# A vision tower on one core: the MLP's norm shared with ScalarE, the final norm spread over three engines

### What is the reference?

```python
for i in range(DEPTH):                      # 4 layers, 8 heads, DIM 128, HID 256, 198 tokens
    ...                                     # attention
    y = layernorm(h, ln2_w[i], ln2_b[i])
    y = gelu(y @ fc1_w[i] + fc1_b[i], approximate=False)
    h = h + (y @ fc2_w[i] + fc2_b[i])
h = layernorm(h, norm_w, norm_b)
h = concatenate([cls_tok, h], axis=1)
...                                         # slice attention, then gate and expert
```

### What does the change do?

In the MLP, VectorE normalises two of the four tiles of a pair and makes a shift (-mean/std) from which ScalarE normalises the other two. A Gelu of one element stands ahead of the MLP's loop, an Exp of one element behind it. In the final norm ScalarE normalises all four tiles, GpSimd multiplies four tiles in one operation where there were two, VectorE adds the bias in one operation, and the steps of several pairs are interleaved. The norm's tables get memory of their own and are loaded after the patches; the copy that the weight products need stands inside the norm's loop, with TensorE's products behind it.

```diff
+            # SyncE, after the patches, ahead of the layers
+            sp.dma_start(wnorm[:, 0, :], D["norm_w_row"].to_broadcast([TT, DIM])).then_inc(n_in, 16)
...
+            sp.dma_start(bnorm[R_OUT:TT, 1, :], D["cls_tok"]).then_inc(n_in, 16)
...
             # GpSimd, final norm
-            pool.wait_ge(w_in, 16 * 20)
+            pool.wait_ge(n_in, 96)
...
-                for i in range(2):
-                    two = x1e[:, b, 2 * i:2 * i + 2, 0:DIM]
-                    last = nc.gpsimd.tensor_tensor(two, two, wnorm[:, :, :], ALU.mult)
+                four = x1e[:, b, :, 0:DIM].rearrange("p (i t) d -> p i t d", i=2)
+                nc.gpsimd.tensor_tensor(four, four, wnorm[:, :, :].unsqueeze(1).to_broadcast([TT, 2, 2, DIM]),
+                                        ALU.mult).then_inc(fin_weighted, 1)
+            def last_step(p, b, ok):
+                if ok(1):
+                    last_weight(p + 1, 1 - b)
+                if ok(3):
+                    inv_std(p + 3, 1 - b, fin_var_eps, fin_normed, fin_rstd)
...
             # VectorE, MLP
+                def normed_half(gp, p, b):
+                    dve.wait_ge(mlp_rstd, START + gp + 1)
+                    dve.wait_ge(mlp_normed_act, START + gp - 1)
+                    nc.vector.scalar_tensor_tensor(out=shift[:, b, :], in0=mv[:, b, 2:4, 0], scalar=-1.0, in1=rstd[:, b, 2:4],
+                                                   op0=ALU.mult, op1=ALU.mult).then_inc(mlp_shift, 1)
+                    dve.wait_ge(mlp_normedT, START + gp)
+                    for t in (0, 1):
+                        last = nc.vector.tensor_scalar(z[:, t, :], H[:, ds(p * 4 + t, 1), :].rearrange("p a d -> p (a d)"),
+                                                       mv[:, b, t, 0:1], rstd[:, b, t:t + 1], ALU.subtract, ALU.mult)
+                    last.then_inc(mlp_normed, 1)
...
             # VectorE, final norm
-            dve.wait_ge(w_in, 16 * 20)
+            dve.wait_ge(n_in, 96)
...
+            def last_step(p, b, ok):
+                if ok(0):
+                    last_bias(p, b)
+                if ok(3):
+                    last_meanvar(p + 3, 1 - b)
+                if ok(2):
+                    last_shift(p + 2, b)
+                if ok(3):
+                    last_eps(p + 3, 1 - b)
+                if ok(4):
+                    last_stats(p + 4, b)
...
+            with dve.Fori(0, NPAIR // 4 - 1) as r:
+                for b in (0, 1):
+                    last_step(2 * r + b, b, lambda k: True)
+            dve.wait_ge(w_in, 16 * 14)
             nc.vector.reciprocal(rtemp[:, :], rtemp[:, :])
             nc.vector.tensor_copy(bxw[:, :, :], bx[:, :].unsqueeze(2).to_broadcast([SD, SH, TT])).then_inc(w_dv, 1)
+            with dve.Fori(NPAIR // 4 - 1, NPAIR // 2 - 2) as r:
...
             # ScalarE, MLP and final norm
+                nc.scalar.activation(table[:, :], table[:, :], ACT.Gelu)
                 act.wait_ge(wb_in, 48 * L + 48)
...
+                def norm_rest(gp, p, b):
+                    act.wait_ge(mlp_shift, START + gp + 1)
+                    act.wait_ge(mlp_normedT, START + gp)
+                    for t in (2, 3):
+                        last = nc.scalar.activation(z[:, t, :], H[:, ds(p * 4 + t, 1), :].rearrange("p a d -> p (a d)"),
+                                                    ACT.Identity, bias=shift[:, b, t - 2:t - 1], scale=rstd[:, b, t:t + 1])
+                    last.then_inc(mlp_normed_act, 1)
+                norm_rest(g0, 0, 0)
                 yTb(g0)
+                norm_rest(g0 + 1, 1, 1)
                 with act.Fori(0, NPAIR // 2 - 1) as r:
                     p = 2 * r
                     for b in (0, 1):
                         gelu(g0 + p + b, b)
                         yTb(g0 + p + b + 1)
+                        norm_rest(g0 + p + b + 2, p + b + 2, b)
...
+                nc.scalar.activation(table[:, :], table[:, :], ACT.Exp)
...
+            def last_norm(p, b):
+                act.wait_ge(fin_shift, START + p + 1)
+                act.wait_ge(fin_done, START + p - 1)
+                for t in range(4):
+                    last = nc.scalar.activation(x1e[:, b, t, 0:DIM], H[:, ds(p * 4 + t, 1), :].rearrange("p a d -> p (a d)"),
+                                                ACT.Identity, bias=fshift[:, b, t:t + 1], scale=rstd[:, b, t:t + 1])
+                last.then_inc(fin_normed, 1)
...
             # TensorE
                 def trb(gp):
                     pe.wait_ge(mlp_normed, START + gp + 1)
+                    pe.wait_ge(mlp_normed_act, START + gp + 1)
...
-            pe.wait_ge(w_in, 16 * 20)
+            pe.wait_ge(w_in, 16 * 14)
             pe.wait_ge(w_dv, 1)
```

More of the change, by code:

```diff
@@ L52, in vit_slice_moe @@
         ve = sb("ve", [TT, 2, 4])
+        spare3 = sb("spare3", [1, 2])
         rstd = sb("rstd", [TT, 2, 4])
+        fshift = sb("fshift", [TT, 2, 4])
+        shift = sb("shift", [TT, 2, 2])
         half = sb("half", [TT, 4])
@@ L56, in vit_slice_moe @@
         spare2 = sb("spare2", [1, 1])
+        table = sb("table", [1, 1])
+        wnorm = sb("wnorm", [TT, 2, DIM])
+        bnorm = sb("bnorm", [TT, 2, DIM])
         tower = ExitStack()
@@ L99, in vit_slice_moe @@
         SL = SH * SM
-        wnorm = sb("wnorm", [TT, 2, DIM])
-        bnorm = sb("bnorm", [TT, 2, DIM])
         slicing = ExitStack()
@@ L238, in vit_slice_moe @@
         mlp_rstd = counter("mlp_rstd")
+        mlp_shift = counter("mlp_shift")
         mlp_normed = counter("mlp_normed")
+        mlp_normed_act = counter("mlp_normed_act")
         mlp_normedT = counter("mlp_normedT")
@@ L250, in vit_slice_moe @@
         fin_rstd = counter("fin_rstd")
+        fin_shift = counter("fin_shift")
         fin_normed = counter("fin_normed")
@@ L313, in vit_slice_moe @@
         gate_made = counter("gate_made")
+        n_in = sem("n_in")
         w_in = sem("w_in")
@@ L362, in _ @@
                                  D["patches"][ds(it * NBUF + b, 1)].rearrange("a p c t -> (a p) (c t)")).then_inc(p_in[b], 16)
+            sp.dma_start(wnorm[:, 0, :], D["norm_w_row"].to_broadcast([TT, DIM])).then_inc(n_in, 16)
+            sp.dma_start(wnorm[0:R_OUT, 1, :], D["norm_w_row"].to_broadcast([R_OUT, DIM])).then_inc(n_in, 16)
+            sp.dma_start(wnorm[R_OUT:TT, 1, :], D["zero_row"]).then_inc(n_in, 16)
+            sp.dma_start(bnorm[:, 0, :], D["norm_b_row"].to_broadcast([TT, DIM])).then_inc(n_in, 16)
+            sp.dma_start(bnorm[0:R_OUT, 1, :], D["norm_b_row"].to_broadcast([R_OUT, DIM])).then_inc(n_in, 16)
+            sp.dma_start(bnorm[R_OUT:TT, 1, :], D["cls_tok"]).then_inc(n_in, 16)
             with sp.Fori(0, LAYERS) as L:
@@ L411, in _ @@
             loads = [
[L412 to L417, removed]
                 (wx[:, :, :], D["wx"].rearrange("(h d) n -> d h n", h=SH)),
@@ L498, in _ @@
             nc.gpsimd.memset(half[:, :], -0.5)
+            nc.gpsimd.memset(table[:, :], 0.0)
             nc.gpsimd.memset(QK[:, :, :, :, :].bitcast(f32), 0.0)
@@ L509, in inv_std, with inv_std_mlp @@
                 nc.gpsimd.tensor_tensor(rstd[:, b, :], ve[:, b, :], half[:, :], ALU.pow).then_inc(s_pw, 1)
+            def inv_std_mlp(gp, b):
+                pool.wait_ge(mlp_normed_act, START + gp - 1)
+                inv_std(gp, b, mlp_var_eps, mlp_normed, mlp_rstd)
             def add_row(gp, p, s_z, row, s_out):
@@ L544, in _ @@
                 pool.wait_ge(wb_in, 48 * L + 48)
-                inv_std(g0, 0, mlp_var_eps, mlp_normed, mlp_rstd)
+                inv_std_mlp(g0, 0)
                 with pool.Fori(0, NPAIR // 2 - 1) as r:
@@ L548, in _ @@
                         p = 2 * r + b
-                        inv_std(g0 + p + 1, 1 - b, mlp_var_eps, mlp_normed, mlp_rstd)
+                        inv_std_mlp(g0 + p + 1, 1 - b)
+                        pool.wait_ge(mlp_normed_act, START + g0 + p + 1)
                         add_row(g0 + p, p, mlp_normed, fbrow, mlp_bias_in)
-                inv_std(g0 + NPAIR - 1, 1, mlp_var_eps, mlp_normed, mlp_rstd)
+                inv_std_mlp(g0 + NPAIR - 1, 1)
                 for p in (NPAIR - 2, NPAIR - 1):
+                    pool.wait_ge(mlp_normed_act, START + g0 + p + 1)
                     add_row(g0 + p, p, mlp_normed, fbrow, mlp_bias_in)
             pool.wait_ge(tower_added, START + 1 + LAYERS * NPAIR)
-            pool.wait_ge(w_in, 16 * 20)
+            pool.wait_ge(n_in, 96)
             nc.gpsimd.memset(x1e[:, :, :, DIM:DIM + 1], 1.0)
@@ L565, in last_weight @@
                 pool.wait_ge(fin_normed, START + p + 1)
-                for i in range(2):
-                    two = x1e[:, b, 2 * i:2 * i + 2, 0:DIM]
-                    last = nc.gpsimd.tensor_tensor(two, two, wnorm[:, :, :], ALU.mult)
[L569 to L577, removed]
+                four = x1e[:, b, :, 0:DIM].rearrange("p (i t) d -> p i t d", i=2)
[6 more added lines that the diff above has]
+                    inv_std(p + 3, 1 - b, fin_var_eps, fin_normed, fin_rstd)
```

(80 more changed lines are left out.)

### Where does the old version spend its time?

How to read it: one execution, slowest core, us unless ns; L and a number is a source line. 1 busy time by engine, 2 the same in 40 slices (tenths; PEclk the granted TensorE clock), 3 DMA queues, 4 the chain that set the end, 5 groups by cost and what they waited for, 6 DMA issues and landing times.

```text
span 6844.0 us, 206963 instructions
## 1 busy us (share of the span) xinstructions
PE 6347.3 (93%) x61394; PEld 5071.4 (74%) x61394; DVE 5544.4 (81%) x18001; ACT 4421.5 (65%) x9012; POOL 2350.4 (34%) x2063
## 2 busy tenths in 40 slices
PE   8899999998999999899999998999999806999989
PEld 8877777776777777677777776777777605888855
DVE  1288888887888887788888887888887797888855
ACT  2277777765777776577777765777776502555555
POOL 0022222263222223522222263222223584444432
PEclk9999999999999999999999999999999957999989
DMA  7644444302444441044444302444441000000002
GB/s 252 225 133 130 129 130 129 92 0 82 130 130 130 129 130 32 11 134 130 130 129 130 101 0 80 130 130 130 129 128 35 14 0 0 0 0 0 0 14 64
DMA packets 561048, 616.86 MB, mean 90 GB/s; under 512 B 85972, under 2 KB 511056, under 8 KB 560912
## 3 DMA queue, kind: packets, MB, share of 16 engines
q1 hardware_dynamic: 560914, 615.28, 30.2%
HBM read 394.28 MB, written 220.60 MB: 90 GB/s over the span
## 4 chain that ended last, share of the span: by engine, by line
PE 87%; DVE 4%; ACT 4%; issue 3%; DMA 0%; POOL 0%; SPq 0%; DVEq 0%; ACTq 0%; POOLq 0%
PE ps L1472 14%; PE ps L1447 13%; PE ps L1487 13%; PE ps L1624 6%; PE ps L1380 4%; PE ps L1513 4%; PE ps L1633 3%; PE ps L1528 3%; PE ps L1419 3%; PE ps L1412 3%; PE ps L1414 3%; ACT U L1253 2%; PE ps L1771 2%; PE ps L1676 2%; PE ps L1689 2%
## 5 line engine op out<-in xcount | busy, mean ns | idle before, releaser
L1178 ACT ACTIVATE U<-ps 99x396 f32<-99x396 f32 x4096 | 1992.7, 500 | 746.8 <-PE ps L1472 696.1
L728 DVE TENSOR_REDUCE mx<-ps 99x2 f32<-99x394 f32 x4096 | 2207.8, 563 | 236.6 <-PE ps L1447 206.3
L509 POOL TENSOR_TENSOR rstd<-ve,half 99x4 f32<-99x4 f32 x704 | 720.8, 1024 | 3514.0 <-DVE ve L699 2759.9
L1447 PE MATMUL ps<-QK 96*99 96x198 f32 x8192 | 1575.1, 284 | 13.5 <-DMA QK<-parts_d 9.6
L1472 PE MATMUL ps<-QK 112*99 112x198 f32 x8192 | 1572.3, 284 | 5.5 <-ACT QK L1168 3.7
L1447 PEld LDWEIGHTS ps<-QK 96*99 96x99 f32 x8192 | 1057.7, 167 | 337.7 <-issue 211.5
L1472 PEld LDWEIGHTS ps<-QK 112*99 112x99 f32 x8192 | 1039.9, 166 | 285.3 <-issue 125.4
L1487 PE MATMUL ps<-U 99*32 99x198 f32 (+1 forms) x16384 | 954.0, 338 | 0.5
L1487 PEld LDWEIGHTS ps<-U 99*32 99x32 f32 (+1 forms) x16384 | 392.0, 109 | 215.5 <-ACT U L1178 2.0
L1633 PE MATMUL ps<-w,U 128*99 128x128 f32 x4096 | 489.4, 273 | 0.0
L1633 PEld LDWEIGHTS ps<-w,U 128*99 128x99 f32 x4096 | 456.8, 166 | 1.2 <-issue 0.7
(11 more groups left out here) (175 smaller groups left out, 11075.9 us busy)
## 6 DMA issues: line engine op xcount, KB each, us to landing
parts_d<-parts SPq DMA_DIRECT2D x256, 792.0 KB, 3.3
QK<-parts_d SPq DMA_DIRECT2D x1536, 99.0 KB, 2.2
QK<-parts_d SPq DMA_DIRECT2D x3072, 49.5 KB, 2.1
U<-in_patches SPq DMA_DIRECT2D x128, 588.0 KB, 4.5
out_h<-H SPq DMA_DIRECT2D x128, 96.0 KB, 1.8
w<-in_fc_w SPq DMA_DIRECT2D x8, 128.0 KB
wqkv<-in_qkv_w SPq DMA_DIRECT2D x4, 192.0 KB
wc<-in_conv_w SPq DMA_DIRECT2D x1, 384.0 KB
```

Of the source, the lines that this page charges most:

```text
L509: nc.gpsimd.tensor_tensor(rstd[:, b, :], ve[:, b, :], half[:, :], ALU.pow).then_inc(s_pw, 1)
L728: nc.vector.reduce_max(mx[:, qt, 2 * t:2 * t + 2], bank(S_BANK + u % 2, TT, W2).rearrange("p (e m) -> p e m", e=2)[:, :, 0:VT], AX.X).then ...
L1178: nc.scalar.activation(PT[:, v, :], bank(T_BANK + v % 2, TT, W2), ACT.Exp, scale=SCALE).then_inc(probs_ready, 1)
L1447: last = nc.tensor.matmul(ps[0:TT, S_BANK + u % 2, e * NT:(e + 1) * NT], QK[0:96, b, t, 0, jj * NT + qt * TT:jj * NT + (qt + 1) * TT], QK[ ...
```

### How fast was the old version?

| what | value |
|---|---|
| time, median of 3 | 6848.75 us (6844.96 to 6854.31) |
| profiled execution, own time | 6845.76 us |
| its span, mean granted TensorE clock | 6844.0 us, 0.964 |
| busy in the span | TensorE 93%, VectorE 81%, ScalarE 65%, GpSimd 34% |
| MLP of the last layer, 5230 to 5440 us | of 210 us: TensorE 198.4, VectorE 177.4, ScalarE 130.8, GpSimd 128.7; clock 1.00 |
| final norm, 5480 to 5680 us | of 200 us: VectorE 190.6, GpSimd 169.8, TensorE 0, ScalarE 0; clock 0.50 |
| one power on GpSimd (L509) | 1024 ns in the mean |
| attention's Exp on ScalarE (L1178) | 4096 executions, no table load among them |

### What did the forecast say?

The prediction took TensorE to bound the MLP, and VectorE and GpSimd to share the final norm. Gains of 58 + 36 + 17 + 10 - 2 = 119 us gave 6730 us, between 6703 and 6762.

### Faster or slower?

Change in run time: -2.2%.

The kernel takes 6699.99 us after the change (median of 4 runs, 6697.94 to 6702.16) against 6847.84 us before: a ratio of 0.9784, 95% interval 0.9769 to 0.98, so 2.2% faster. The forecast was 6730 us with a range from 6703 us: right in direction, and 3 us outside the range.

A forecast was written before the change was run, and what follows sets the result against it.

The forecast's parts named there:

- Gain: 58 us: MLP of all four layers: the idle time ahead of TensorE's first product, 58.0 us in all, goes with the table reloads.
- the reload would go if Gelu was set ahead of the loop: MLP: ScalarE's 124 Gelu table reloads of 1.28 us go, as the attention loop, entered with Exp in place, has none.
- TensorE would keep the end in the MLP: MLP: TensorE still bounds it, while ScalarE takes on 0.82 us of norm a pair and VectorE loses 0.56 us.
- The way for the change to be slower: MLP: table still reloaded, ScalarE's 0.82 us a pair delays TensorE in 256 pairs; 210 us more, about 6998 us; chance 0.03.
- 61 us forecast after the loads' cost: Final norm and the products behind it: 36 + 17 + 10 us gained, less 2 us for early loads.
- 36 forecast: Final norm's loop: 64 pairs, each 0.57 us shorter, give 36 us.
- its start 16.4 (17): Start of the final norm: the 16.67 us until the tables had landed go, counted as 17 us.
- the weight products behind it 11.0 (10): Behind the final norm: VectorE's 10.33 us wait for the weight products goes, as TensorE makes them during the norm.
- The six early loads of the norm's tables: Early loads of the final norm's tables: they may give back 2 us of the gain.
- The 2.65 us a pair: Final norm: time a pair falls from 3.22 to 2.65 us, with VectorE at about 2.1 us plus a short shift.

### Why was the prediction right in direction and 30 us short?

**The main cause.** The kernel became 147.9 us faster. About 80 us of that come from one line, a Gelu of a single element ahead of the MLP's loop, which does away with the 124 table loads that ScalarE made inside it (four are left, ahead of the loops); with that line alone taken out, the changed kernel took 6783.41 us instead of 6699.99, or 0.99 of the kernel before instead of 0.9784. An Exp of one element behind the loop gives some 3 to 4.5 us more. Another 62 to 64 us come from the final norm: with the norm's part of the change alone the kernel took 6789.42 us, against 6851.39 for the kernel before in the same comparison, and in the trace the norm's stretches became 64 us shorter.

**The step that failed: "Gain: 58 us" for the MLP.** The prediction took the idle time that the profile showed ahead of the MLP's first product, 58.0 us, for all that the reloads cost. That the reload made TensorE wait was right, but this term was mis-sized, as the marked idle time was only a part of what the waits cost: the four MLP loops became 78.7 us shorter, and the three ways from one MLP to the next 4.5 us, 83 in all. With the Gelu and Exp of one element as the only additions to the kernel before, it already took 6765.46 us, 86 less, and its loops 877.9 us against 877.4 for the whole change. So nothing of the missing 25 us came from dividing the norm. The row wasn't all reload either: 7.2 us of idle time are left ahead of the same product after the change, at the starts of the loops, and 124 waits of 0.41 us make the other 51. So 51 us were marked, and some 80 came back.

What the row didn't show is seen from start to start. A pair without a reload takes 3.42 us from one first product to the next. Before, two pairs with one reload took 7.52 us instead of 6.85, so a reload cost 0.67 us in this stretch, where the trace marks 0.41 us of idle time. The rest has two parts. First, the first product began 2.33 us after the second products ahead of it instead of 1.75, which is 0.58 us late; about 0.17 us of that lies under the second products' recorded ends, which run past the point where the next product would have started. Secondly, the product that came after the wait took 1.59 us instead of 1.50, and the turning behind it began 1.43 us after its start instead of 1.33 to 1.34, so about 0.09 us came after the wait. The idle time holds neither.

124 times 0.67 us is 83, and the loops became 78.7 us shorter. The 4 us between them lie at the start of two loops: in the traced run of the kernel before, TensorE's granted clock rose from 0.50 (1.2 GHz) to full (2.4 GHz) one pair earlier in the second and third layer's MLP (in the mean of the loop's first 7.4 us it is 0.77 and 0.75 there, 0.50 in the first and fourth layer). The second pair's first product took 1.59 us in these two, and 3.00 us in the first and fourth layer and in all four after the change. What TensorE did before doesn't tell these layers apart: it was busy for 1.0 of the 6.6 us ahead of the second layer's loop and for 1.1 of the 6.7 us ahead of the fourth's. In two other kernels with the reload, one with and one without the divided norm, that product took 3.00 us in every layer, and the loops took 960.1 us, 82.7 more than after the change.

The 4.5 us between the layers come from the Exp behind the loop: before, ScalarE loaded a table at the start of the next attention, between TensorE's turned tiles and the copy that TensorE waited for (a load of 1.28 us from 1606.49 us on); after, it loads while the last products run. The three stretches between the MLPs take 3140.1 to 3141.2 us in the three kernels that have the Exp, and 3145.1 and 3143.9 in the two that don't, so 3 to 4.5 us; no kernel had the Exp as its only addition.

**That the reload would go if Gelu was set ahead of the loop: right**, read from the attention loop, which is entered with Exp in place and has no loads. Of 124 loads inside the loops none is left; 4 stand ahead of the loops and 4 behind them.

**That TensorE would keep the end in the MLP, with ScalarE's new work off its path: right.** In 190 us of the last layer's MLP TensorE is busy for 190 us after the change, ScalarE for 145. It follows that dividing the norm bought nothing there: without it, with the tables alone, TensorE is busy for the same 190 of 190 us, with VectorE at 175. The way for the change to be slower, the table still reloaded and ScalarE's share of the norm in TensorE's way, would have cost 210 us by the prediction; with the reload put back beside the divided norm, two pairs took 7.52 us, just as before the change. ScalarE's 0.88 us a pair for its two norms found room in its idle time.

**The final norm: 61 us forecast after the loads' cost, 64 measured.** Its loop gave 36.6 us (36 forecast, 2.62 us a pair for 2.65), its start 16.4 (17), the weight products behind it 11.0 (10). The six early loads of the norm's tables, put at 2 us, can have cost about 1 us: the first MLP begins at 1351.5 us instead of 1351.3, though a table load of 1.28 us ahead of the first layer's attention went as well, and with the norm's part alone, which keeps that load, it begins at 1352.5. With the Gelu alone taken out of the change it began at 1353.0, so such starts scatter by more than that.

The 2.65 us a pair came out nearly, but in part by luck, as the forecast named no path that makes it. It put GpSimd at 1.0 us for the power and at most 1.76 for the weights, and VectorE at about 2.1 and a short shift. GpSimd's one weight operation took 1.18 us where two had taken 1.76, and neither engine was full: in 144 us GpSimd was busy for 118.6 and VectorE for 131. Read from the timeline, a chain over three engines closes the round of two pairs. GpSimd's multiplication (from 5392.21 us) ends together with VectorE's shift (5393.41), which the forecast had taken for short; ScalarE's four norms wait for that shift and end at 5395.27; GpSimd then multiplies what they wrote, makes its power and begins the next such multiplication at 5397.45, 5.24 us after the first. No run took a link of this chain away. Its lines stand in the last section.

So one size, 25 us in the MLP with the ways between its layers, and about 3 us in the norm make nearly all of the 30 us between 6730 and 6699.99, and the range ended 3 us too early.

### What carries over to other kernels?

Price a wait on a pipelined engine by the distance from start to start, with and without it, and not by the idle time that the profile marks: here the reloads' part of the row was 51 us, and some 80 came back. Look for table loads inside a loop whose first use of a table differs from what stands before the loop; one tiny operation ahead of it settled the table here. And where one engine is busy for the whole of a stretch, try first whether work moved between the others buys anything: of the MLP's part of this change the one line counted, the divided norm didn't.

### What did the runs show of the hardware?

A short VectorE operation can take as long as the GpSimd operation beside it. In the final norm of the kernel after, the shift on 4 elements takes 0.12 us in one pair and about 1.07 in the next; the long ones begin while GpSimd multiplies the weights and end with it, and VectorE's statistics take their usual 0.87 us beside the same multiplication. In this timeline GpSimd's operation ends at 5393.39 us, the shift at 5393.41:

```profile
5389.84 0.12 DVE L935 SCALAR_TENSOR_TENSOR fshift<-mv,rstd 99x4 f32<-99x4 f32 x1
...
5392.21 1.18 POOL L583 TENSOR_TENSOR x1e<-x1e,wnorm 99x512 f32<-99x512 f32 x1
5392.34 1.07 DVE L935 SCALAR_TENSOR_TENSOR fshift<-mv,rstd 99x4 f32<-99x4 f32 x1
...
5393.62 1.65 ACT L1351 ACTIVATE x1e<-H,fshift,rstd 99x128 f32 x4 [1.79 <-DVE fshift L935]
...
5395.33 0.87 DVE L916 BATCH_NORM_STATS2 bnst<-H 99x6 f32 x4
5395.34 1.18 POOL L583 TENSOR_TENSOR x1e<-x1e,wnorm 99x512 f32<-99x512 f32 x1 [0.77 <-ACT x1e L1351]
...
5396.48 1.01 POOL L519 TENSOR_TENSOR rstd<-ve,half 99x4 f32<-99x4 f32 x1
5396.67 0.69 DVE L940 TENSOR_TENSOR H<-x1e,bnorm 99x512 f32 x1 [0.47 <-POOL x1e L583]
...
5397.45 1.18 POOL L583 TENSOR_TENSOR x1e<-x1e,wnorm 99x512 f32<-99x512 f32 x1
```

The Trainium skill, "SBUF — State Buffer", section "SBUF: two separate sides", says that VectorE and GpSimd share a pair of memory ports as an exclusive lock, which a VectorE operation with two inputs in SBUF needs while GpSimd reads SBUF, and that the loser stands for the whole instruction; for the multiplication the trace agrees, as the shift has two such inputs and ends within 0.02 us of GpSimd's operation. For GpSimd's power it doesn't: VectorE's bias addition has two inputs in SBUF too and took 0.69 us in the middle of a power (5396.67 to 5397.36 us, in 5396.48 to 5397.49), as long as the last one with nothing beside it; there the measurement decides. What the 0.9 us in every second pair costs the norm was not tried.

On ScalarE a table load cost its own duration and hardly more here. Behind the last Gelu of a layer ScalarE's timeline has no gap: the Gelu ends at 5370.98 us, the load begins at 5371.00, and the next operation at 5372.29.

```profile
5369.72 1.26 ACT L1317 ACTIVATE U<-ps,cols 128x396 f32<-128x396 f32 x2 [1.59 <-PE ps L1715]
...
5371.00 1.28 ACT L1340 ACT_TABLE_LOAD   x1
...
5372.29 0.20 ACT L1340 ACTIVATE table<-table 1x1 f32<-1x1 f32 x1
```

The Trainium skill, "ScalarE: Activation LUTs", section "What ACT_TABLE_LOAD costs", gives about 1283 ns for the load, which the trace shows too, and about 1380 ns of draining on top of it. In this trace the way from the Gelu's end to the next operation's start is 1.31 us in all; the measurement decides.
